# Selective scan, experts, attention and MLP in one kernel: half of the causal convolution taken off TensorE, half of the expert mix formed as products and summed on GpSimd, and a new instruction order

**Profile.** The page is one execution under the profiler, slowest core; times in us unless marked ns, Lnnn a source line. Parts: engine busy times, 40 slices in busy tenths (PEclk is TensorE's granted clock), DMA queues, the critical chain, the costliest instruction groups (busy, mean ns, idle before and its releaser), DMA issues.

```text
span 1692.0 us, 24281 instructions
## 1 busy us (share of the span) xinstructions
PE 1544.1 (91%) x7911; PEld 812.3 (48%) x7911; DVE 1436.9 (85%) x2695; ACT 1263.8 (75%) x2160; POOL 1162.3 (69%) x1019
## 2 busy tenths in 40 slices
PE   4566899999999999999999999999999799999997
PEld 2123344443444444344444434344444578878885
DVE  5899989999999999999999999998541488898874
ACT  5776888989889898989888898986656555555552
POOL 5997787878778787878778787877212355555552
PEclk8668899999999999999999999999999899999999
DMA  5000000000000000000000000002000000000000
GB/s 155 1 0 1 19 2 18 11 10 19 1 20 1 19 8 14 16 5 20 1 20 1 19 7 13 20 1 86 8 15 20 1 1 13 14 13 14 13 13 27
DMA packets 14689, 27.87 MB, mean 16 GB/s; under 512 B 3853, under 2 KB 4438, under 8 KB 14042
## 3 DMA queue, kind: packets, MB, share of 16 engines
q1 hardware_dynamic: 14554, 26.24, 5.8%
HBM read 9.46 MB, written 4.19 MB: 8 GB/s over the span
## 4 chain that ended last, share of the span: by engine, by line
PE 62%; DVE 19%; POOL 9%; issue 5%; ACT 4%; DMA 1%; SPq 1%; POOLq 0%; ACTq 0%; DVEq 0%
PE bank L997 14%; PE bank L1074 8%; PE bank L706 7%; POOL sum_fast L621 6%; PE bank L1492 5%; DVE state_fast L603 5%; PE bank L1468 5%; PE bank L675 5%; PE bank L491 4%; PE bank L654 2%; PE bank L497 2%; PE bank L853 1%; PE bank L1512 1%; DVE gate_fast L756 1%; POOL prob_fast L1057 1%
## 5 line engine op out<-in xcount | busy, mean ns | idle before, releaser
L621 POOL TENSOR_TENSOR sum_fast<-sum_fast,state_fast 128x512 f32<-128x512 f32 x448 | 575.9, 1285 | 56.6 <-DVE state_fast L603 23.3
L603 DVE TENSOR_TENSOR_SCAN state_fast<-state_fast,bank 128x512 f32<-128x512 f32 x512 | 593.8, 1201 | 7.8 <-ACT bank L570 5.1
L1013 ACT ACTIVATE prob_fast<-bank 128x1024 f32<-128x1024 f32 x320 | 325.5, 1019 | 113.1 <-PE bank L997 107.6
L997 PE MATMUL bank<-stacks_fast 64*128 64x512 f32 (+3 forms) x2048 | 361.9, 463 | 21.8 <-ACT prob_fast L1013 16.8
L588 ACT ACTIVATE state_fast<-chan_all_kept,neg_a_fast 128x512 f32<-128x512 f32 x512 | 351.2, 713 | 18.2 <-POOL sum_fast L621 9.0
L1057 POOL TENSOR_SCALAR_AFFINE_SELECT prob_fast<-prob_fast 128x512 f32<-128x512 f32 x256 | 175.6, 698 | 237.9 <-ACT prob_fast L1013 237.9
L997 PEld LDWEIGHTS bank<-stacks_fast 64*128 64x128 f32 x2048 | 171.6, 186 | 249.5 <-issue 120.3
L1074 PE MATMUL bank<-prob_fast,v_ext_fast 128*32 128x512 f32 (+3 forms) x2048 | 178.3, 443 | 8.0 <-POOL prob_fast L1057 7.9
L1681 POOL TENSOR_TENSOR cell_a_fast<-th_fast,cell_a_fast 128x512 fp32r<-128x512 f32 x64 | 103.3, 1613 | 97.5 <-ACT cell_a_fast L1553 97.5
L675 PE MATMUL bank<-resid_m_fast,xnt_g_fast 128*128 128x512 f32 x256 | 143.3, 655 | 16.2 <-DVE gate_fast L756 8.1
L491 PE MATMUL bank<-xnt_s_fast,taps_fast 128*128 128x512 f32 (+3 forms) x256 | 128.7, 650 | 16.9 <-DVE chan_all_kept L546 10.1
(11 more groups left out here) (205 smaller groups left out, 2507.2 us busy)
## 6 DMA issues: line engine op xcount, KB each, us to landing
stacks_fast<-parts_fast SPq DMA_DIRECT2D x128, 64.0 KB
stacks_fast<-rest_fast SPq DMA_DIRECT2D x128, 32.0 KB
out_x<-f_out_fast SPq DMA_DIRECT2D x16, 256.0 KB, 2.0
x_res_kept<-in_x SPq DMA_DIRECT2D x1, 2048.0 KB, 15.8
chan_all_kept<-in_h_t SPq DMA_DIRECT2D x2, 1024.0 KB, 8.6
x_res_kept<-in_x SPq DMA_DIRECT2D x1, 1024.0 KB, 11.4
chan_all_kept<-in_w_t SPq DMA_DIRECT2D x3, 256.0 KB, 2.9
x_res_kept<-in_x SPq DMA_DIRECT2D x2, 256.0 KB, 3.9
```

Of the source, the lines that this page charges most:

```text
L603: dve.tensor_tensor_scan(h[:], h[:], self.banks[0][:], 0.0, ALU.mult, ALU.add).then_inc(self.v_scan.sem)
L621: pool.tensor_tensor(total[:], total[:], h[:], ALU.add).then_inc(self.p_sum.sem)
L997: ins = pe.matmul(self.scores(b, step)[:, c:c + SEQ - P * kt], rows[:, 1, h // 2, P * kt:P * kt + P], rows[:, 0, h // 2, P * kt:SEQ], star ...
L1013: act.activation(self.probs[u % 2][:, i * 1024:(i + 1) * 1024], self.scores(b, 5 * g + n)[:], ACT.Exp, scale=SCALE).then_inc(self.a_prob.sem)
```

**Old kernel.**

- time, median of 3 runs: 1694.11 us (1693.48 to 1696.14)
- the profiled execution, its own time: 1693.58 us
- its span in the trace: 1692.0 us
- TensorE busy: 1544.1 us, 91% of the span
- VectorE busy: 1436.9 us, 85%
- ScalarE busy: 1263.8 us, 75%
- GpSimd busy: 1162.3 us, 69%
- mean granted TensorE clock: 0.965

**Reference program.**

```python
# per sequence x: 512 tokens x 128 features
xr = layernorm(x) @ W_in.T                       # 512 channels: 256 to the scan, 256 to the gate
x_ssm, res = xr[:256], xr[256:]
x_conv = silu(conv(x_ssm, conv_w, 4 taps back in time) + conv_b)
delta  = softplus(x_conv);  A = -exp(A_log)      # 16 states for each channel
h = exp(delta * A) * h + x_conv * x_conv         # scan over time
x = x + (x_conv * sum_n(h) * silu(res) + D * x_conv) @ W_out.T

xn = layernorm(x)
w = gate(xn)                                     # 8 weights for a token, at most two of them nonzero
x = x + xn @ Wp.T + bp + sum_e w[e] * (xn @ We[e].T + be[e])

x = x + attention(layernorm(x))                  # 16 heads, causal, low-rank Q/K/V, rotary part
x = x + mlp(layernorm(x))                        # 3 gated/GELU layers of 512, ternary weights
```

**Change tried.**

1. Convolution of the second channel half (`ct` = 1): one plain matmul instead of four shifted ones. ScalarE forms the newest tap with the bias from the bank, VectorE adds the other three taps from the bank with three shifted multiply-adds, then clips in a fourth instruction in SBUF. The first half stays as it was.
2. Experts 0 to 3: one VectorE multiplication of 128x512 by the broadcast weights into a new buffer `g_prod`, and three GpSimd additions (256, 128 and 128 columns) that end in `own`. Experts 4 to 7 stay on VectorE as before.
3. All keys of the order are new, for both phases. The first three sequences have shifts of their own (only the first had before), and the strands of phase two have none any more (they went unused there before too: phase two is sorted without shifts).
4. Clips of attention in the general pass move to GpSimd. That pass runs only if data-dependent flags ask for it.

```diff
-PERIOD, F_PERIOD = 70617, 26589
+PERIOD, F_PERIOD = 72141, 24942
...
-    "dve_scans": [2331, 3103, 5716, 7006, 10776, 11405, 15403, 19025, 22133, 23491, 26711, 27747, 28561, 30863,
...
+    "dve_scans": [-17145, -16172, -13502, -5437, 148, 966, 2090, 3666, 5295, 7822, 10637, 11054, 11429, 13163, 14625,
...
+    "pool_g_sums": [121001, 125717, 128186, 128689],
...
-EDGE_OF = {0: 0, NSEQ - 3: 1, NSEQ - 2: 2, NSEQ - 1: 3}
+EDGE_OF = {0: 0, 1: 1, 2: 2, NSEQ - 3: 3, NSEQ - 2: 4, NSEQ - 1: 5}
...
+        self.g_prod = [sb(f"g_prod{i}", [P, SEQ]) for i in range(2)]
...
@@ -483,13 +485,14 @@
             if ct == 0:
                 pe.wait_ge(self.a_s_xnt.sem, self.a_s_xnt.at(b))
                 if b == 0:
-                    pe.wait_ge(self.v_taps.sem, self.v_taps.at(0, 1))
+                    pe.wait_ge(self.v_taps.sem, self.v_taps.at())
             else:
                 pe.wait_ge(self.v_s_clip.sem, self.v_s_clip.at(b, 0))
 
-            for back in range(TAPS):
-                ins = pe.matmul(bank[:, back:], self.taps[:, ct, back], xnt[:, 0:SEQ - back], start=(back == 0),
-                                stop=(back == TAPS - 1))
+            for back in range(TAPS if ct == 0 else 1):
+                c = self.taps[:, back] if ct == 0 else w[:, P:2 * P]
+                ins = pe.matmul(bank[:, back:], c, xnt[:, 0:SEQ - back], start=(back == 0),
+                                stop=(ct == 1 or back == TAPS - 1))
             ins.then_inc(self.t_s_in.sem)
             yield
             pe.wait_ge(self.v_s_conv.sem, self.v_s_conv.at(b, ct))
@@ -507,6 +510,13 @@
         for ct in range(CT):
             xc, tmp, gate, raw = self.chan(b, ct)
             yield
+            if ct == 1:
+                act.wait_ge(self.t_s_in.sem, self.t_s_in.at(b, 1))
+                if b:
+                    act.wait_ge(self.v_s_y.sem, self.v_s_y.at(b - 1, 0))
+                act.activation(tmp, bank[:], ACT.Identity, bias=self.conv_b[:, 1:2],
+                               scale=self.conv_w[:, TAPS - 1:TAPS]).then_inc(self.a_s_tap.sem)
+                yield
             act.wait_ge(self.v_s_conv.sem, self.v_s_conv.at(b, ct))
             act.activation(xc, tmp, ACT.Exp, scale=-1.0).then_inc(self.a_s_sig.sem)
             act.wait_ge(self.a_s_sig.sem, self.a_s_sig.at(b, 3 * ct))
@@ -536,11 +546,21 @@
         for ct in range(CT):
             xc, tmp, gate, raw = self.chan(b, ct)
             yield
-            dve.wait_ge(self.t_s_in.sem, self.t_s_in.at(b, ct))
-            i = CT * b + ct - 3
-            if i >= 0:
-                dve.wait_ge(self.v_s_y.sem, self.v_s_y.at(i // CT, i % CT))
-            dve.tensor_scalar(tmp, bank[:], self.conv_b[:, ct:ct + 1], -40.0, ALU.add, ALU.max).then_inc(self.v_s_conv.sem)
+            if ct == 0:
+                dve.wait_ge(self.t_s_in.sem, self.t_s_in.at(b, 0))
+                if b > 1:
+                    dve.wait_ge(self.v_s_y.sem, self.v_s_y.at(b - 2, 1))
+                dve.tensor_scalar(tmp, bank[:], self.conv_b[:, 0:1], -40.0, ALU.add, ALU.max).then_inc(self.v_s_conv.sem)
+            else:
+                dve.wait_ge(self.a_s_tap.sem, self.a_s_tap.at(b))
+                for back in range(1, TAPS):
+                    if back > 1:
+                        dve.wait_ge(self.v_s_tap.sem, self.v_s_tap.at(b, back - 2))
+                    dve.scalar_tensor_tensor(out=tmp[:, back:], in0=bank[:, 0:SEQ - back],
+                                             scalar=self.conv_w[:, TAPS - 1 - back:TAPS - back],
+                                             in1=tmp[:, back:], op0=ALU.mult, op1=ALU.add).then_inc(self.v_s_tap.sem)
+                dve.wait_ge(self.v_s_tap.sem, self.v_s_tap.at(b, 2))
+                dve.tensor_scalar(tmp, tmp, -40.0, None, ALU.max).then_inc(self.v_s_conv.sem)
             yield
             dve.wait_ge(self.t_s_res.sem, self.t_s_res.at(b, ct))
             dve.tensor_scalar(raw, bank[:], -40.0, None, ALU.max).then_inc(self.v_s_clip.sem)
...
@@ -658,7 +678,7 @@
 
 
     def pe_g_turn(self, b):
-        yield from self.pe_turn("g", b, self.banks[3], [(self.v_g_acc, self.v_g_acc.at(b - 1, 27))] if b else
+        yield from self.pe_turn("g", b, self.banks[3], [(self.v_g_acc, self.v_g_acc.at(b - 1, 11))] if b else
                                 [(self.a_fold_g, self.a_fold_g.at(0, 4))])
 
     def pe_g_residuals(self, b):
@@ -669,7 +689,7 @@
             if r == 0:
                 pe.wait_ge(self.a_g_xnt.sem, self.a_g_xnt.at(b))
             elif r == 1 and b:
-                pe.wait_ge(self.v_g_acc.sem, self.v_g_acc.at(b - 1, 31))
+                pe.wait_ge(self.v_g_acc.sem, self.v_g_acc.at(b - 1, 15))
             elif r > 1:
                 pe.wait_ge(self.v_g_ss.sem, self.v_g_ss.at(b, r - 2))
             pe.matmul(banks[3 + half][:], xnt[:, k * P:(k + 1) * P], self.resid_m[:, half * 512:(half + 1) * 512],
@@ -701,8 +721,10 @@
                 pe.wait_ge(self.a_g_wt.sem, self.a_g_wt.at(b))
             elif e == 1:
                 pe.wait_ge(self.a_g_own.sem, self.a_g_own.at(b))
+            elif e < 6:
+                pe.wait_ge(self.v_g_prod.sem, self.v_g_prod.at(b, e - 2))
             else:
-                pe.wait_ge(self.v_g_acc.sem, self.v_g_acc.at(b, 4 * e - 5))
+                pe.wait_ge(self.v_g_acc.sem, self.v_g_acc.at(b, 4 * e - 21))
             pe.matmul(banks[3 + e % 2][:], xnt[:, k * P:(k + 1) * P], self.we_t[:, half * 512:(half + 1) * 512],
                       start=True, stop=True).then_inc(self.t_g_exp.sem)
 
@@ -809,27 +831,49 @@
 
     def dve_g_experts(self, b):
 
+
         dve, banks, acc = self.dve, self.banks, self.v_g_acc
         w9 = self.gate[:, 64:100].rearrange("p (k e) -> p k e", k=NT)
         for e in range(8):
             half, k = divmod(e, NT)
+            bank = banks[3 + e % 2]
             yield
             if e == 0:
                 dve.wait_ge(self.v_g_c.sem, self.v_g_c.at(b, 11))
                 dve.wait_ge(self.a_g_own.sem, self.a_g_own.at(b))
             dve.wait_ge(self.t_g_exp.sem, self.t_g_exp.at(b, e))
+            if not half:
+                if b or k > 1:
+                    dve.wait_ge(self.p_g_sum.sem, self.p_g_sum.at(0, 12 * b + 3 * (k - 2) + 2))
+                dve.tensor_tensor(self.g_prod[k % 2][:].rearrange("p (e f) -> p e f", e=4),
+                                  bank[:].rearrange("p (e f) -> p e f", e=4),
+                                  w9[:, k, 0:4].unsqueeze(2).to_broadcast([P, 4, P]), ALU.mult).then_inc(self.v_g_prod.sem)
+                continue
             for i in range(4):
                 if i > 1:
-                    dve.wait_ge(acc.sem, acc.at(b, 4 * e + i - 2))
-                elif half:
-                    dve.wait_ge(acc.sem, acc.at(b, 4 * (e - 4) + 2 + i))
+                    dve.wait_ge(acc.sem, acc.at(b, 4 * k + i - 2))
+                elif i == 1:
+                    dve.wait_ge(self.p_g_sum.sem, self.p_g_sum.at(b, 3 * k + 2))
                 row = self.own[:, k] if i % 2 else self.x_res[:, b * NT + k]
-                dve.scalar_tensor_tensor(out=row, in0=banks[3 + e % 2][:, i * P:(i + 1) * P],
-                                         scalar=w9[:, k, half * 4 + i:half * 4 + i + 1], in1=row,
+                dve.scalar_tensor_tensor(out=row, in0=bank[:, i * P:(i + 1) * P],
+                                         scalar=w9[:, k, 4 + i:5 + i], in1=row,
                                          op0=ALU.mult, op1=ALU.add).then_inc(acc.sem)
         yield
-        dve.wait_ge(acc.sem, acc.at(b, 31))
+        dve.wait_ge(acc.sem, acc.at(b, 15))
         dve.tensor_tensor(self.x(b), self.own[:], self.x(b), ALU.add).then_inc(self.v_g_x.sem)
+
+    def pool_g_sums(self, b):
+        pool, done = self.pool, self.p_g_sum
+        for k in range(NT):
+            prod, row = self.g_prod[k % 2], self.own[:, k]
+            yield
+            pool.wait_ge(self.v_g_prod.sem, self.v_g_prod.at(b, k))
+            pool.tensor_tensor(prod[:, 0:256], prod[:, 0:256], prod[:, 256:512], ALU.add).then_inc(done.sem)
+            pool.wait_ge(done.sem, done.at(b, 3 * k))
+            pool.tensor_tensor(prod[:, 0:P], prod[:, 0:P], prod[:, P:2 * P], ALU.add).then_inc(done.sem)
+            pool.wait_ge(self.a_g_own.sem, self.a_g_own.at(b))
+            pool.wait_ge(done.sem, done.at(b, 3 * k + 1))
+            pool.tensor_tensor(row, row, prod[:, 0:P], ALU.add).then_inc(done.sem)
 
 
 
...
-        for ct in range(CT):
-            yield
-            dve.wait_ge(self.a_fold_s.sem, self.a_fold_s.at())
-            dve.tensor_tensor(self.taps[:, ct], self.w_in[:, ct * P:(ct + 1) * P].unsqueeze(1).to_broadcast([P, TAPS, P]),
-                              self.states[ct - CT][:].rearrange("p (a b) -> p a b", a=TAPS), ALU.mult).then_inc(self.v_taps.sem)
+        yield
+        dve.wait_ge(self.a_fold_s.sem, self.a_fold_s.at())
+        dve.tensor_tensor(self.taps[:], self.w_in[:, 0:P].unsqueeze(1).to_broadcast([P, TAPS, P]),
...
```

(143 more changed lines are left out.)

138 lines of the change are left out of this document (15 added, 123 removed).

**Estimate beforehand.** TensorE and VectorE together bound phase one's 75.4 us sequence, VectorE fullest; 0.6 us less work plus 0.6 us less idle, 1.2 us a sequence, gives 16 us over 13 periods: 1694 minus 16 is 1678 us, range 1653 to 1702.

**Outcome.** Change in run time: -0.41%.

| | before | changed |
|---|---|---|
| median | 1693.69 us (5 runs) | 1688.33 us (1683.98 to 1690.14, 5 runs) |
| ratio to before | | 0.9959, 95% interval 0.9948 to 0.9970 |
| profiled execution, its own time | 1693.58 us | 1688.33 us |
| its span in the trace | 1692.0 us | 1683.4 us |

The change makes the kernel 5.4 us faster, where 16 us were forecast. First the profile page of the changed kernel: span, busy time by engine, the granted TensorE clock in 40 slices (tenths), and the chain that ended last, by engine.

What follows compares the result with a forecast made beforehand.

Steps and rivals of the forecast that it cites:

- TensorE loses 2.6 us a sequence: Phase one, second channel half: three of four matmuls go; four take 3.42 us, so TensorE loses 2.6 us a sequence.
- VectorE's new instructions: Phase one: four products of about 0.69 us, three taps of about 0.73 us, a clip of 0.4 to 0.9 us.
- VectorE, the fullest engine, sets the period: Phase one: 0.6 us less VectorE work and 0.6 us less idle time, 1.2 us a sequence.
- GpSimd gains 5.1 us and stays below the other two: Phase one: four times 512 added columns cost GpSimd about 5.1 us a sequence; it stays below TensorE and VectorE.
- The new order was put at nothing either way: The new order and the own shifts at the start were taken to gain or cost nothing.
- The rival that the prediction named: ScalarE and GpSimd lists, in order and nearly full: VectorE waits one more microsecond a sequence; about 1700 us; slower had 0.21.
- 13 equal periods: Phase one: the 1.2 us gain was counted over 13 sequence periods, giving 16 us.

**Why the prediction had the direction right and the size wrong.**

The prediction took VectorE for the engine that sets the period of a sequence, let it lose 0.6 us of work and 0.6 us of waiting, and made 16 us of that in 13 sequences: 1678 us. The kernel came out at 1688.3 us against 1693.7, 5.4 us faster, inside the range but a third of the forecast. The direction came true for another reason than the one given.

**The main cause.** In the changed kernel a wait of TensorE for GpSimd's causal masks holds the steady period up, and neither VectorE's work nor TensorE's explains it. GpSimd works through its list in order, and two masks whose input is ready stand behind four additions of scan states of 1.3 us each. TensorE idles about 2.2 us at that point in each sequence, and in most sequences its granted clock falls to half behind the wait, which costs another 1.5 to 2.0 us: the sequences without a fall take 73.1 us, those with one 74.6 to 75.1. With two keys of the order changed and nothing else, so that one piece of masks comes ahead of two of the additions and the next ahead of one, the kernel took 1657.5 us, 30.8 us less, at a period of 72.0 us and full clock. With GpSimd's new additions cut to 8 columns it took 1659.6 us. With VectorE's three taps cut to 8 columns, 1.6 us a sequence less in these instructions, it took 1689.4 us: no gain. That last run weighs less than the others, since two other VectorE instructions took longer in it and VectorE's busy time fell by only 1.4 us over 420.

**Where the 5.4 us come from.** Not from the moved work. The old work in the new order took 1683.9 us, so the new order and shifts gain 9.8 us by themselves, and adding the moved work to that order costs 4.5 us again (ratios to before of 0.9912 to 0.9947 and 0.9948 to 0.9970, only just apart). Inside the span the two are nearly equal, 1681.9 and 1683.4 us at the median; the rest is time outside the span, 1.6 to 2.3 us in the executions without the moved work and 3.0 to 4.9 us with it. What that time is stays open.

**Step by step.**

- *TensorE loses 2.6 us a sequence.* About right: with the masks moved and the clock up, its busy time is 68.8 us a sequence with the moved work and 71.6 with the old, 2.8 less. In the changed kernel, falls of the clock included, it falls by 33 us in all, 2.1 a sequence, and that did not become a shorter period. In the new order TensorE waits 1.5 us for the masks with the old work and 2.2 us with the moved work; the longer wait goes with the falls of the clock, of which there are nearly none with the old work and ten with the moved work.
- *VectorE's new instructions.* The prices were right (0.67, 0.75 and 0.65 us). VectorE's busy time fell from 72.0 to 70.1 us a sequence, but with the old work in the new order it was already at 70.5, so the moved work is only 0.4 us of that.
- *VectorE, the fullest engine, sets the period, and 0.6 us less work with 0.6 us less waiting shorten it by 1.2 us.* This is the step that failed. VectorE idles in 25 of 420 us of the changed kernel, and with its work left as it is and two masks moved the period fell to 72.0 us. Over the first nine periods a sequence did get 1.1 us shorter (75.4 to 74.2 us), but that it is so near 1.2 is luck: the old work in the new order has a steady period of 74.6 us too.
- *GpSimd gains 5.1 us and stays below the other two, so it does not matter.* Wrong twice. It gained 6.6 us, since an addition of 128 columns took 0.46 us and one of 256 took 0.73 us, more than in proportion to 1.3 us for 512. And a mean load of 62.4 in 70 us says nothing of when the one result comes that TensorE waits for. The chain of waits hinted at it already before the change, with 8% through GpSimd's additions in the stretch of two sequences from 600 to 760 us.
- *The new order was put at nothing either way.* Wrong, and this is the largest term: the old work ran 9.8 us faster in the new order, and 26.7 us faster with the two masks moved as well (1667.0 us). The moved work also needs keys that fit it: in the old order, with keys of my own for its new pieces, it took 1823.8 us, where VectorE waited 5.65 us for product buffers that GpSimd still held; what the best keys would give there is not known.
- *The rival that the prediction named, one microsecond of VectorE waiting for ScalarE and GpSimd lists in each sequence, at 1700 us.* It names the culprit nearly right, full lists in order, but the wait hit TensorE and its clock, and the time of 1700 us did not come.
- *13 equal periods.* The first sequence comes out 5.7 us earlier and the next nine gain 10.1 us, together nearly the 16 us of the forecast, but the last six give 10.1 us back; phase two gains 2.9 us. With the two masks moved the last six take 368.2 us instead of 375.9 (365.8 before), so most of what they give back goes with the masks too. Why the old order ends phase one faster still was not tried.

**What the moved work is worth.** With the masks moved in both, old work and moved work take 1667.0 and 1657.5 us, periods of 73.4 and 72.0 us. So it is worth 9.4 us once TensorE is not held up by these masks. The way is not the forecast one: VectorE's work is 70.2 us a sequence with the old work and 70.5 with the moved work, while TensorE's falls from 71.6 to 68.8. With the moved work VectorE is busy 411.3 of 420 us; that it then sets the period is likely, but no run tried it.

The Trainium skill, "GPSIMD Engine Reference", section "4.1 Engine selection", advises against additions on GpSimd, at about twice VectorE's time for two inputs. Here an addition of 128x512 took 1.31 us on GpSimd, and the one of that size on VectorE 0.75 us in the kernel before, so the trace agrees roughly. What counted in this kernel was another thing: the place of the masks in GpSimd's list.

**What to carry to other kernels.**

Work that is moved to an engine with room is paid for where another engine waits for that engine's next result: before the move, list what stands in the list ahead of each result that the full engines need, and put short, urgent pieces before long, patient ones. With engines above 90% busy, the order of the instruction lists can be worth more than the work that is moved (here 9.8 us against a loss of 4.5, or a gain of 9.4 with the masks out of the way), so test order and work apart, in all four combinations. Taking work from an engine on trial says little until its total busy time has been read again, since its other instructions can get longer. A wait of TensorE that comes back in each round is to be priced with the fall of the clock behind it.

**What the runs showed of the hardware.**

- Thirteen TensorE waits of 1.8 to 2.7 us for masks stand in the changed kernel between 250 and 1160 us. Ten were followed by about 3.4 us at half the granted clock and three by none, at the same place with the same wait (2.24 and 2.23 us, for instance). With the old work in the new order the waits there were 1.2 to 1.6 us, with no fall behind them, and the one fall of that kernel's steady part came behind a wait of 2.5 us. In the kernel before, waits of 1.2 and 1.6 us in most sequences had no fall behind them, and its one fall came behind a wait of 1.9 us. The price of a fall was 1.5 to 2.0 us a sequence.
- GpSimd's additions took 0.20 us for 8 columns, 0.46 us for 128, 0.73 us for 256 and 1.31 us for 512.
- One and the same VectorE addition of 128x512 in SBUF, the sum of the experts added to the residual, took 0.75 us in the kernel before, 0.98 in the changed kernel and 1.64 with the taps cut. In that last run it began 0.2 us after a GpSimd addition of 1.27 us had begun (664.90 and 664.71 us) and ended 0.55 us after it, and the two GpSimd masks behind that took 1.67 us together instead of 1.22.
- The time outside the span was 1.5 to 2.7 us in the executions with the old work and 1.8 to 5.0 us in those with the moved work, whatever the order. It differs between executions of one kernel: with the masks moved two had 1.9 us and two 4.7 and 4.9.
